# Attention in eight turns: sums of a query half in one block, transposes moved ahead of the second block, reciprocal moved behind the norms

### What is the reference?

```python
def _L0_attn_ref(x, Wq, Wk, Wv, Wo):        # x: (8, 256, 512), already layer-normed
    B, T, C = x.shape                       # HQ, HKV = 16, 4; Dh = 32; g = 4
    Q = (x @ Wq).reshape(B, T, HQ, Dh).transpose(0, 2, 1, 3)
    V = (x @ Wv).reshape(B, T, HKV, Dh).transpose(0, 2, 1, 3)
    Q = rmsnorm(Q)
    K = rmsnorm(V)
    Q = Q.reshape(B, HKV, g, T, Dh)
    scores = jnp.einsum('bhgtd,bhsd->bhgts', Q, K)
    p = jax.nn.softmax(scores, axis=-1)
    y = jnp.einsum('bhgts,bhsd->bhgtd', p, V)
    y = y.reshape(B, HQ, T, Dh).transpose(0, 2, 1, 3).reshape(B, T, C)
    return rmsnorm(y @ Wo)
...
x = x + _L0_attn_ref(_layernorm(x, axis=-1), L0_attn_Wq, L0_attn_Wk, L0_attn_Wv, L0_attn_Wo)
x = x + _L0_xattn_ref(ctx_2048, ctx_2048, _layernorm(x, axis=-1), L0_xattn_ssm_kernel, L0_xattn_D, 8)
x = x + _L0_ffn_ref(_layernorm(x, axis=-1), L0_ffn_w_gate, L0_ffn_w_up, L0_ffn_w_down, L0_ffn_subln_weight)
```

### What was edited?

In a middle turn the first half's weight sums (4 matmuls in the source) leave the run of query products. The eight value sums of that half, which stood as two groups of four among scores 12 to 15, and these weight sums become one block behind score 12: 24 recorded matmuls. The transposes of the previous row's result (`q2_transpose(i - 1, 0)`) go ahead of score 15. The next queries' transposes (`q_transpose(i + 1)`) go ahead of the second half's block. On VectorE the reciprocal of the first weight sums goes behind the norms and the normalisation of the next queries. Turn 0 is changed likewise, and the last turn is as before.

```diff
--- before.py
+++ after.py
@@ -340,7 +340,6 @@
                 q(1, n // CK, n % CK)
                 scores(0, 2 + n)
             scores(0, 10)
-            sum_weights(0, 0, False)
             scores(0, 11)
             second_half(0, has_prev=False)
 
@@ -352,24 +351,23 @@
                 scores(i, 2 + t)
             for n in range(TT * CK):
                 q(i + 1, n // CK, n % CK)
-                if n == 6:
-                    sum_weights(i, 0, has_prev)
                 scores(i, 4 + n)
             second_half(i, has_prev)
 
         def second_half(i, has_prev=True):
             scores(i, 12)
-            sum_values(i, 0, 0, has_prev)
+            for s in range(TT):
+                sum_values(i, 0, s, has_prev)
+            sum_weights(i, 0, has_prev)
             scores(i, 13)
             scores(i, 14)
-            sum_values(i, 0, 1, has_prev)
-            scores(i, 15)
             if has_prev:
                 q2_transpose(i - 1, 0)
+            scores(i, 15)
+            q_transpose(i + 1, after=has_prev)
             for s in range(TT):
                 sum_values(i, 1, s, has_prev)
             sum_weights(i, 1, has_prev)
-            q_transpose(i + 1, after=has_prev)
             if not has_prev:
                 pe.wait_ge(d_wo.sem, 16)
             for k in range(2):
@@ -699,10 +697,10 @@
             if has_prev:
                 residual_norm(i - 1)
             qk_sums(i + 1, 0, after=older)
-            invert_sums(i, 0)
             qk_sums(i + 1, 1)
             qk_norms(i + 1)
             q_normalise(i + 1)
+            invert_sums(i, 0)
             outputs(i, 0)
             q_low(i + 1)
             for n in (1, 2):
```

### What did one profiled run look like?

How to read it: one execution, slowest core, us unless ns; L and a number is a source line. 1 busy time by engine, 2 the same in 40 slices (tenths; PEclk the granted TensorE clock), 3 DMA queues, 4 the chain that set the end, 5 groups by cost and what they waited for, 6 DMA issues and landing times.

```text
span 625.6 us, 9933 instructions
## 1 busy us (share of the span) xinstructions
PE 582.7 (93%) x2601; PEld 325.7 (52%) x2618; DVE 485.0 (78%) x942; ACT 459.0 (73%) x788; POOL 364.0 (58%) x330
## 2 busy tenths in 40 slices
PE   6799999999999998978999999999889999999996
PEld 5444454535453542456777777775334444444443
DVE  3628778787787884555787879988999989989964
ACT  1263767676677666348888888989988888888983
POOL 1042626262625445545777777875776777777763
PEclk9989999999999997999999999999999999999999
DMA  8794346556464737036565655654144354444331
GB/s 290 234 266 92 80 99 210 122 180 134 168 136 166 174 113 176 25 98 172 151 195 171 182 174 162 193 151 130 47 94 101 90 115 101 97 104 101 77 91 52
DMA packets 84797, 86.23 MB, mean 138 GB/s; under 512 B 42720, under 2 KB 58592, under 8 KB 84768
## 3 DMA queue, kind: packets, MB, share of 16 engines
q1 hardware_dynamic: 84768, 85.89, 49.7%
HBM read 51.71 MB, written 4.28 MB: 89 GB/s over the span
## 4 chain that ended last, share of the span: by engine, by line
PE 29%; DVE 11%; issue 5%; POOL 5%; DMA 3%; ACT 2%; DVEq 1%; POOLq 0%; SPq 0%; ACTq 0%
PE ps L842 22%; PE ps L1250 3%; PE ps L1262 3%; DVE toep L1475 2%; POOL big L1609 2%; DMA act8t<-ys 2%; DVE mb L1479 1%; DVE st L1404 1%; PE ps L1305 1%; DVE x_all L1399 1%; POOL ys L1617 1%; DVE ot L1513 1%; POOL r L1605 1%; DVE ps L1421 1%; DVE mx L1425 1%
## 5 line engine op out<-in xcount | busy, mean ns | idle before, releaser
L842 PE MATMUL ps<-kv,toep 128*128 128x288 f32 x640 | 157.3, 407 | 5.6 <-DVE big L887 2.6
L842 PEld LDWEIGHTS ps<-kv,toep 128*128 128x128 f32 x640 | 120.8, 190 | 41.4 <-issue 7.4
L1262 PE MATMUL ps<-wt,xqt 128*128 128x512 bf16 x496 | 116.7, 379 | 11.0 <-DVE toep L1475 10.1
L770 POOL TENSOR_TENSOR pts<-big 128x512 f32<-128x512 f32 x64 | 84.9, 1335 | 53.3 <-ACT big L483 53.1
L483 ACT ACTIVATE big<-ps,kscale 128x512 f32<-128x512 f32 x128 | 85.1, 686 | 37.7 <-PE ps L285 35.2
L1609 POOL TENSOR_TENSOR big<-toep,wst 128x512 f32<-128x512 f32 x64 | 82.9, 1298 | 44.3 <-DVE toep L1475 42.3
L1262 PEld LDWEIGHTS ps<-wt,xqt 128*128 128x128 bf16 x512 | 48.7, 98 | 71.5 <-DVE toep L1475 15.3
L285 PE MATMUL ps<-qx,kx 128*128 128x512 f32 x128 | 76.0, 619 | 6.5 <-DMA qx<-kv 4.6
L830 POOL TENSOR_TENSOR kv<-ctx 128x768 f32<-128x768 f32 (+1 forms) x32 | 52.6, 1644 | 28.2 <-PE ps L842 21.6
L646 DVE RECIPROCAL yt<-ps 128x256 f32<-128x256 f32 (+1 forms) x24 | 54.8, 2285 | 17.1 <-PE ps L307 17.1
L895 DVE TENSOR_REDUCE qo<-big 128x2048 f32 (+1 forms) x30 | 67.7, 2256 | 0.0
(11 more groups left out here) (138 smaller groups left out, 967.8 us busy)
## 6 DMA issues: line engine op xcount, KB each, us to landing
qx<-kv SPq DMA_DIRECT2D x128, 128.0 KB, 2.4
wst<-in_wall SPq DMA_DIRECT2D x12, 1024.0 KB, 6.5
wst<-in_wall SPq DMA_DIRECT2D x48, 256.0 KB, 3.5
toep<-krows SPq DMA_DIRECT2D x32, 256.0 KB, 3.6
ctx<-in_ctxt SPq DMA_DIRECT2D x32, 192.0 KB, 2.6
qo<-in_xt SPq DMA_DIRECT2D x8, 512.0 KB, 3.8
out_y<-ot SPq DMA_DIRECT2D x16, 256.0 KB, 2.3
conv_part<-qo SPq DMA_DIRECT2D x14, 256.0 KB, 2.8
```

The source lines that it names most:

```text
L770: nc.gpsimd.tensor_tensor(pts[:, n % 6, :], pt[:, 0, kv, gp * C:(gp + 1) * C], pt[:, 1, kv, gp * C:(gp + 1) * C], ALU.add).then_inc(s_ps.s ...
L842: mm = pe.matmul(m.ps[:, LB * r + lb, :].rearrange("p (b s) -> p b s", s=WIDE)[:, :, 0:PAIRS], m.toep[r][:, d * P:(d + 1) * P], m.kv[r][:, ...
L1262: mm = pe.matmul(bank[:, n % 2, :], xqt[r][:, k, :], wt[:, k, n * C:(n + 1) * C], start=(k == 0), stop=(k == CK - 1))
```

### What were the times without the change?

| | |
|---|---|
| time, median of 3 runs | 628.34 us (628.29 to 628.85) |
| span of the profiled execution | 625.6 us |
| TensorE (PE) busy in it | 582.7 us (93%) |
| VectorE (DVE) busy | 485.0 us (78%) |
| ScalarE (ACT) busy | 459.0 us (73%) |
| GpSimd (POOL) busy | 364.0 us (58%) |
| 128x512 exponential (L483, ACT), mean of 128 | 686 ns |
| 128x512 reciprocals and halves (L646, DVE), mean of 24 | 2285 ns |
| TensorE granted clock, attention after 36 us | 1.00 |

### What was expected?

TensorE was taken to set the pace, 29.2 us a middle turn. Net +0.5 us in each of six middle turns, a like amount in turn 0 and nothing in the last made about +3.4 us: 631.6 us, range 629.2 to 634.2.

### Did it help?

The edit cost 1.1% of the run time.

The changed kernel took 638.00 us as the median of four executions (633.98 to 639.52) against 628.60 us for the kernel before: a ratio of 1.0114, 95% interval 1.0078 to 1.015, so it is slower by 1.1%. The two kernels were later timed beside each other on two more occasions, with ratios of 1.0046 (1.0011 to 1.008) and 1.0089 (1.0058 to 1.0119). The loss is there each time, but its size is not 9.4 us each time, and why is half of the question.

A forecast was written before the change was run, and what follows sets the result against it.

The forecast's parts named there:

- The direction: Whole kernel: slower, to 631.6 us, with chance 0.75; same 0.12, faster 0.13.
- The forecast of 0.5 us for each middle turn: Attention: net +0.5 us in each of six middle turns, as waits outweigh about 1 us a turn gained.
- The two chains in attention: Before a middle turn's output projection: transposes and sums put it at 142.75 us, VectorE's first output comes at 142.6.
- The second chain: VectorE: norms 2.5 us earlier, the 3.36 us reciprocal behind them; reciprocal ends at 141.9, first output at 142.6 us.
- the copy's chain: Next queries' transposes wait for ScalarE's copy: TensorE idle 1.6 us, projection at 142.75 instead of 142.24 us.
- The sum handed the middle turns' loss on to the end: After attention: TensorE-bound later stages hand on the whole loss of about 3.4 us.

### Why the prediction missed

**The main cause.** The prediction was 631.6 us in a range to 634.2, slower by 3.3 us over 628.3; the first four executions gave 638.0 us, 9.4 more than the kernel before. Two parts make that up. The larger one is TensorE's clock, whose mean was 0.982 in these four executions, against 0.992 in the one execution of the kernel before for which the clock was read at that time. The other is the longer turn of attention: at equal clock the changed kernel costs 3.1 us (± 0.3, by 66 executions of the kernel before and 16 later ones of the changed kernel on two occasions, which by themselves give 2.5 and 3.9). In an execution at the same mean clock of 0.992 as the kernel before, the convolution starts 3.0 us later, ends 3.0 us later, and the span is 2.9 us longer (628.5 against 625.6); in another of the changed kernel without a low clock in middle turns or the convolution it starts 3.8 us later. In numbers, the mean of the first four, 637.4 us at a mean clock of 0.982, is 628.0 us for the kernel before at a clock of 0.992, 3.1 for the change at equal clock, 4.8 for the clock (0.0103 at 0.47 us per 0.001, a slope fitted over all executions), and 1.5 more than that slope gives.

**The direction, and the loss at equal clock: right.** The forecast of 0.5 us for each middle turn was measured as 0.6 to 0.7 (29.83 to 29.96 us a turn at full clock against 29.2 to 29.3), and the start of the convolution slipped by 3.0 and 3.8 us in two traces where 3.4 were forecast (added to 628.3 they give 631.7, not the 631.6 of the forecast, which changes nothing here). The one middle turn that takes 29.84 us in the kernel before was not lengthened, which in the first of these traces keeps the sum below seven times 0.6.

**The two chains in attention: right in kind and nearly in size.** The prediction named two chains that would end together at the output projection of a turn, 0.15 us apart. The first, the next queries' transposes waiting for ScalarE's copy of the previous rows, ends last in the changed kernel: in a middle turn at full clock TensorE waits 1.34 us for the copy (forecast 1.6) and reaches the projection at 175.43 us. It got there 0.97 us after the start of the weight sums; in a turn where the output had been ready for 1.9 us it was 0.96. So that start isn't held by the output. The second chain, the reciprocal of 3.36 us behind the norms, ends 0.26 us earlier: the squares of the last query product start at 165.53 us, the norms and the normalisation end at 171.09, the reciprocal at 174.44, and the first output is there at 175.17.

That the second chain holds about two thirds of the loss by itself was shown by taking the first away. With the next queries' transposes put back behind the second block, and nothing else undone, a turn still took 29.63 to 29.69 us: TensorE stood 0.78 us before the second block for the last exponential and 0.27 us before the projection for the first output. A gap of 1.34 us was thus worth 0.2. With the first block split as well, the projection starts at 173.46 behind an output ready at 173.40, and a turn takes 29.63 us. In the kernel before the reciprocal started ahead of the squares and held VectorE 1.4 us beyond them (squares ready at 134.68 us, their reduction at 136.10), yet the output was ready 0.6 us before its use.

The reverse, the reciprocal alone put back and the copy's wait left, wasn't run; as the copy's chain ends last in the changed kernel, the estimate from its starts is that it would give back next to nothing. Nor was a kernel run in which the last exponentials alone are late (joined into one block, 24 matmuls keep ScalarE idle for 1.85 us). With the transposes put back, the starts without the wait for the output give 29.2 us a turn, an estimate too, so little is left for them.

**The step that failed: every duration was taken at full clock.** The sum handed the middle turns' loss on to the end at the pace of the kernel before, and put TensorE's clock at nothing without a reason; by the fit it was 4.8 of the 9.4 us. The range, 2.4 us below and 2.6 above, had no room for it. In the first trace of the changed kernel the clock went to its lower level (1.2 instead of 2.4 GHz) at 140.5 us, right behind a 1.34 us gap of a middle turn (TensorE had started again at 140.26), and the same transposes and sums that take 1.06 and 1.92 us in the next turn took these:

```profile
139.54 0.58 ACT L486 COPY qo<-ps 128x512 f32 x1
...
140.26 1.70 PE L266 MATMUL ps<-ident,qn 128*128 128x128 f32 x8 [1.34 <-ACT qo L486]
...
141.89 2.92 PE L320 MATMUL ps<-big,vo 128*32 128x512 f32 x16
```

That turn took 31.46 us instead of 29.83. The clock came back at 143.8 us. It fell again at 297.5 us, in the convolution behind gaps of 2.64 and 2.00 us, and at 621.8 us behind gaps of 1.77 and 1.14 us near the end, in code that the change doesn't touch; attention was then 5.4, the end of the convolution 7.8 and the end 11.6 us behind. The Trainium skill's "TensorE: Matmul & The Clock Gate", Part 1, says that a monitor watches how busy TensorE is and that its window is "free-running", so that the same kernel meets it at another point each time. The traces agree in what they can show: the kernel before stood at full clock at 280 and at 615 us in one execution and lost it at both in another, behind gaps that were the same within 0.01 us (2.64 us, and 1.78 and 1.11 us), for 2.4 us more.

**What stays open.** The kernel before has the lower clock as well, down to 0.978 in 66 executions spread over 627.3 to 635.3 us, so the low clock of the four is in part the luck of the draw: 9 of those 66 had a mean clock of 0.981 or less, against three of the four. The 628.6 us that they were compared with was lucky as well, as the median of the 66 is 630.0. Whether the change adds to it isn't settled. For it speaks the turn that lost the clock right behind the new gap, and the mean clock of all 20 executions of the changed kernel, 0.0024 below that of the kernel before with a standard error of 0.0011 (0.0017 ± 0.0013 without the first four, which raised the question); also that three variants in which the 1.34 us gap is filled or shorter kept 0.988 to 0.989. Against it speak two other traces of the changed kernel that lost no middle turn, and executions beside the kernel before on one occasion at the same mean clock (0.986 both). If real, it is worth 0.0024 at 0.47 us per 0.001, some 1.1 us. The 1.5 us by which the first four executions lie above the slope are not explained either. Part of it may be the start: in the trace of one of the four the first two projections came 0.4 and 0.8 us later than in the later trace that lost 3.0 us, as they did (0.7 and 1.2 us) in the one that lost 3.8. Why the start varies is open.

### What carries over to other kernels?

Before an engine's waits are counted as the cost of a new order, ask which other engine's chain ends at the same point: here the removal of a 1.34 us wait gave back 0.2 us, because VectorE's output came 0.26 us ahead of the use. A long operation can be free in one place of an engine's list and hold another engine from a later one: the reciprocal ahead of the norms delayed them by 1.4 us at no cost, and behind them, with the wait for the copy taken away, it still held the turn 0.4 us longer. And where a kernel's TensorE has gaps of one to three microseconds, take the time of few executions together with their mean clocks: compare levels at equal clock, and widen a forecast's range by what the clock alone moves, here 8 us between executions of one kernel.

### What did the runs show of the hardware?

- One core's kernel, unchanged, took from 627.3 to 635.3 us in 66 executions, while its first four lay within 0.7 us of each other. The time followed the mean granted clock of TensorE, 0.47 us for each 0.001.
- Gaps of the same length within 0.01 us, 2.64 us in the convolution and 1.78 and 1.11 us near the end, were followed by the lower clock in one execution of the kernel before and not in another (0.94 against 1.00 in 270 to 300 us, 0.93 against 1.00 in 600 to 625 us).
- A gap of 1.34 us within an otherwise busy stretch was followed by the lower clock once, and was not in the other middle turns of that trace.
- In all nine traces TensorE went to its lower clock in the last turn of attention; in the kernel before it stayed there from 243.2 to 250.0 us.
